# A two-layer recurrent network on one core: TensorE's steps in a loop, half 0's copy of c after h, and 64 columns in place of 96 in the first layer's matmuls

## The edit

TensorE's program for the first 60 of the 64 groups becomes a loop of 30 turns, each of 2 groups, or 8 steps; the last 4 groups stay unrolled. What a wait compares with in the loop is worked out from the loop's counter. The other engines stay unrolled. VectorE's copy of half 0's new c, which the next step reads, is issued after half 0's h instead of ahead of it. The first layer's matmuls stream the tile's own 64 columns, and the 32 zeroed columns ahead of its weights are gone, with the two memsets that filled them.

```diff
-SPARE = 32
-WIDE = SPARE + F
+LOOP_GROUPS = GROUPS - 2 * RING
@@
-        rnn_wx = sbuf("rnn_wx", [128, HALVES, SPARE + TILES * F])
-        rnn_wh = sbuf("rnn_wh", [128, HALVES, SPARE + TILES * F])
+        rnn_wx = sbuf("rnn_wx", [128, HALVES, TILES * F])
+        rnn_wh = sbuf("rnn_wh", [128, HALVES, TILES * F])
@@
-            nc.vector.memset(rnn_wx[:, :, 0:SPARE], 0.0).then_inc(rnn_w_zeroed, 1)
-            nc.vector.memset(rnn_wh[:, :, 0:SPARE], 0.0).then_inc(rnn_w_zeroed, 1)
@@
-                nc.vector.transpose(rnn_z, rnn_acc[:, SPARE:WIDE]).then_inc(rnn_z_turned, 1)
+                nc.vector.transpose(rnn_z, rnn_acc[:, 0:F]).then_inc(rnn_z_turned, 1)
@@
+                    make_h(0, t, p)
                     update(0, gates[0][:, IFG])
-                    make_h(0, t, p)
                     make_h(1, t, p)
@@
             def rnn_columns(w):
-                return lambda j: w[:, F * j:F * j + WIDE]
+                return lambda j: w[:, F * j:F * (j + 1)]
@@
-            for g in range(GROUPS):
+            with pe.Fori(0, LOOP_GROUPS // RING) as n:
+                for r in range(RING):
+                    period(n * RING + r, r)
+            for g in range(LOOP_GROUPS, GROUPS):
                 period(g, g % RING, rnn_steps=T - LEAD - g * PHASES, next_lstm=g + 1 < GROUPS)
```

More of the change, by code:

```diff
@@ L101, in two_layer_program @@
         slot_free = [sem(f"slot_free{r}") for r in range(RING)]
-        rnn_w_zeroed = sem("rnn_w_zeroed")
         parts_zeroed = sem("parts_zeroed")
@@ L152, in _ @@
             sp.dma_start(x_down[:, 0:FIRST_X], x[:, 0:FIRST_X]).then_inc(x_loaded, 16)
-            sp.dma_start(rnn_wx[:, :, SPARE:], rnn_wx_d).then_inc(rnn_wx_loaded, 16)
-            sp.dma_start(rnn_wh[:, :, SPARE:], rnn_wh_d).then_inc(rnn_wh_loaded, 16)
+            sp.dma_start(rnn_wx[:], rnn_wx_d).then_inc(rnn_wx_loaded, 16)
+            sp.dma_start(rnn_wh[:], rnn_wh_d).then_inc(rnn_wh_loaded, 16)
             sp.dma_start(lstm_wx[:], lstm_wx_d).then_inc(lstm_wx_loaded, 16)
@@ L511, in _ @@
             pe.wait_ge(x_loaded, 16)
-            pe.wait_ge(rnn_w_zeroed, 2)
             pe.wait_ge(rnn_wx_loaded, 16)
```

## The program it belongs to

```python
# layer 0, both layers start from h0 = cond; c0 = 0
h = tanh(x[:, t] @ Wx0 + b0 + h @ Wh0);   x1[:, t] = x[:, t] + h
# layer 1
z = x1[:, t] @ Wx1 + b1 + h @ Wh1;        ai, af, ao, ag = split(z, 4)
c = sigmoid(af) * c + sigmoid(ai) * tanh(ag)
h = sigmoid(ao) * tanh(c);                out[:, t] = x1[:, t] + h
```

## Where the time went without the edit

| | |
|---|---|
| median of 3 runs | 632.67 us (628.59 to 635.5) |
| profiled execution | 632.73 us |
| its span | 630.9 us |
| TensorE matmuls, busy | 488.7 us (77%), 21286 instructions |
| TensorE weight loads, busy | 416.2 us (66%), 21286 instructions |
| VectorE busy | 448.3 us (71%) |
| ScalarE busy | 366.2 us (58%) |
| GpSimd busy | 69.1 us (11%) |
| granted TensorE clock | full speed over the whole span |

### Its profile

The page is one execution under the profiler, slowest core; times in us unless marked ns, Lnnn a source line. Parts: engine busy times, 40 slices in busy tenths (PEclk is TensorE's granted clock), DMA queues, the critical chain, the costliest instruction groups (busy, mean ns, idle before and its releaser), DMA issues.

```text
span 630.9 us, 48609 instructions
## 1 busy us (share of the span) xinstructions
PE 488.7 (77%) x21286; PEld 416.2 (66%) x21286; DVE 448.3 (71%) x3111; ACT 366.2 (58%) x1795; POOL 69.1 (11%) x324
## 2 busy tenths in 40 slices
PE   7678877888778778777877877777777777777776
PEld 4667666767667667666766766666666666666664
DVE  5667767777767767776777777677667767666676
ACT  2556656656556556555656666556556556555563
POOL 1111111111011111111111111011010111111100
PEclk9999999999999999999999999999999999999999
DMA  8000000000000000000000000000000000000000
GB/s 278 30 7 9 10 7 8 10 8 9 8 7 10 8 7 10 8 7 9 10 7 9 9 7 9 10 7 9 9 8 9 9 7 10 7 9 9 7 9 7
DMA packets 11012, 9.94 MB, mean 16 GB/s; under 512 B 9632, under 2 KB 10416, under 8 KB 10416
## 3 DMA queue, kind: packets, MB, share of 16 engines
q1 hardware_dynamic: 10504, 6.83, 3.8%
q10 hardware_dynamic: 296, 0.01, 0.0%
HBM read 4.73 MB, written 2.10 MB: 11 GB/s over the span
## 4 chain that ended last, share of the span: by engine, by line
PE 45%; DVE 40%; issue 13%; DMA 1%; SPq 0%; ACT 0%
PE lstm_acc L426 40%; DVE gates L340 8%; DVE bank L325 7%; DVE o_z L330 6%; DVE terms L335 6%; DVE bank L340 6%; PE rnn_acc L426 5%; DVE lstm_z L325 5%; DVE lstm_h L351 3%; DMA lstm_wh<-lstm_wh_dram 1%; SPq L153 0%; DVE lstm_wh L315 0%; SPq L154 0%; SPq L155 0%; DVE rnn_z L310 0%
## 5 line engine op out<-in xcount | busy, mean ns | idle before, releaser
L426 PE MATMUL lstm_acc<-lstm_wh,lstm_h 128*8 128x96 f32 (+2 forms) x12288 | 299.6, 238 | 104.4 <-DVE lstm_h L351 80.2
L426 PEld LDWEIGHTS lstm_acc<-lstm_wh,lstm_h 128*8 128x8 f32 (+1 forms) x12288 | 243.1, 99 | 155.6 <-DVE lstm_h L351 117.5
L240 ACT ACTIVATE rnn_h<-rnn_z,rnn_b 128x8 f32<-128x8 f32 x512 | 126.0, 293 | 112.8 <-DVE rnn_z L310 112.8
L426 PE MATMUL rnn_acc<-rnn_wh,rnn_h 128*8 128x96 f32 (+3 forms) x4096 | 152.7, 247 | 15.3 <-issue 14.6
L325 DVE STREAM_TRANSPOSE bank<-lstm_acc 128x96 f32<-128x96 f32 x256 | 76.4, 298 | 98.7 <-PE lstm_acc L426 98.7
L426 PEld LDWEIGHTS rnn_acc<-rnn_wh,rnn_h 128*8 128x8 f32 (+3 forms) x4096 | 101.6, 100 | 24.6 <-issue 21.1
L184 POOL TENSOR_TENSOR x_in<-x_in,rnn_h 128x16 f32<-128x16 f32 x249 | 54.9, 220 | 530.1 <-ACT rnn_h L240 530.1
L426 PE MATMUL lstm_acc<-lstm_wx,x_in 128*32 128x96 f32 (+1 forms) x3072 | 93.3, 238 | 11.0 <-issue 10.9
L247 ACT ACTIVATE gates<-bank 128x24 f32<-128x24 f32 x256 | 48.7, 190 | 72.7 <-DVE bank L325 71.6
L426 PEld LDWEIGHTS lstm_acc<-lstm_wx,x_in 128*32 128x32 f32 x3072 | 77.7, 110 | 15.9 <-issue 15.2
L335 DVE SCALAR_TENSOR_TENSOR terms<-gates 128x16 f32<-128x16 f32 x512 | 86.0, 168 | 0.0
(11 more groups left out here) (35 smaller groups left out, 186.5 us busy)
## 6 DMA issues: line engine op xcount, KB each, us to landing
y_dram<-y_down SPq DMA_DIRECT2D x64, 32.0 KB, 1.5
x_down<-x_dram SPq DMA_DIRECT2D x1, 1888.0 KB, 10.2
lstm_wx<-lstm_wx_dram SPq DMA_DIRECT2D x1, 1024.0 KB, 7.5
lstm_wh<-lstm_wh_dram SPq DMA_DIRECT2D x1, 1024.0 KB, 9.2
rnn_wx<-rnn_wx_dram SPq DMA_DIRECT2D x1, 256.0 KB, 3.4
rnn_wh<-rnn_wh_dram SPq DMA_DIRECT2D x1, 256.0 KB, 3.2
x_down<-x_dram SPq DMA_DIRECT2D x1, 96.0 KB, 7.1
x_down<-x_dram SPq DMA_DIRECT2D x1, 64.0 KB, 2.1
```

What stands on the lines that cost most here:

```text
L240: nc.scalar.activation(rnn_h[:, (s + 1) % STEPS, k, cols(p + 1)], z[:, k, cols(p)], TANH, bias=rnn_b[:, k:k + 1]).then_inc(rnn_h_ready[k], 1)
L426: last = nc.tensor.matmul(acc[LANES * j:LANES * j + m, 0:moving.shape[-1]], stationary, moving, start=start, stop=True, skip_group_check=True,
```

## Expected

Bound: one recurrence, h through TensorE's products, transposes, gates and c to h again. 528 us (240 steps), 38 (16 steps), 16 (start and end) and 2 beside the span make 584; with jumps back about 592, range 575 to 655.

## Measured

Faster: a run takes 8.6% less time than it did.

The changed kernel takes 577.52 us (575.97 to 578.87, median of 4 runs), against 631.78 us of the kernel before in the same comparison: a ratio of 0.9138, with a 95% interval of 0.9082 to 0.9195. The profiled execution took 577.51 us, and its span is 575.7 us.

What follows compares the result with a forecast made beforehand.

Steps and rivals of the forecast that it cites:

- the gaps on TensorE: 56 us in which TensorE has its operands but does not start, read as code loading; the loop removes them in 240 steps.
- its other side: Strongest case for a slower kernel: code fetched again at every jump while TensorE stands, gaps kept, 683 us; chance of slower 0.26.
- 2.2 us for a step without a gap: Loop steps whose code stays on TensorE: 240 x 2.2 = 528 us, from two gap-free steps 2.18 us apart.
- the swap brings little: Half 0's h ahead of c's copy: little gain, since half 1's h, unmoved, limits the second half of the products.
- The narrower first-layer matmuls are off the path: First layer on TensorE: the shorter matmuls fall in time that TensorE has to spare; no size given.
- 0.3 us for each of 29 jumps back: Cost added for TensorE's jumps at the loop's end, a guess within the sizes of the present gaps.
- register arithmetic for the waits: Working out the loop's wait values on TensorE: should run while TensorE waits for h; no size given.
- the terms for the start, the end and the last 16 steps: Time outside the 240 steps: 16 steps at 2.4 = 38 us, start and end 16 us.
- The way to a slower kernel: At each of 29 jumps TensorE waits for code, 1.5 us per 32 KB; about 50 us added, 683 us; slower 0.26.

## Looking back

### Why the prediction was right

The kernel went from 631.8 to 577.5 us, and 592 us was predicted, in a range from 575 to 655; the measured time lies near the lower end. The main cause of the 54 us is that TensorE's unrolled program ran at the pace at which its code comes in, and that the loop of 8 steps keeps its 85 KB on the engine. Put on the kernel before by itself, the loop took 583.6 us against 637.9 us; with everything but the loop, the kernel took 637.5 us. Instruction transfers fell from 166 to 16, and the time in which TensorE stood with its operands ready from 54.3 to 4.8 us. The swap of half 0's h with the copy of c is worth 6 to 7 us on top of the loop. These do not add up to the 54 us exactly, since the kernel before took 631.8 us in one comparison and 637.9 us in the other.

- That the gaps on TensorE, 56 us of the chain, are code loading, and that they go: right, but what sets their size was left open. The prediction has the gaps come as often as the transfers, and its other side adds the jumps to them as if each crossing of a block had its gap. There were 110 gaps to 166 transfers. They are what is left of a pace of about 3.8 us for 256 instructions when the work in them takes less: with 16 more instructions a step, the unrolled kernel took 693.9 us in place of 637.5, 3.5 us for each further block, while the loop of 8 steps with the same instructions kept its turn of 17.3 us. With the work shortened (64 columns, earlier h), the unrolled kernel's gaps grew to 76.6 us and its time stayed. The sum did not depend on this: both readings give the same kernel without gaps.
- 2.2 us for a step without a gap, 240 of them: right but for the swap. A turn of 8 steps took 17.54 us without the swap, 2.19 us a step, and 17.32 us with it, 2.165 us a step. That is 8 us less over 240 steps, nearly all of it the swap's.
- That the swap brings little, since half 1's h, unmoved, limits the second half of the products: this step failed. With the order put back, a turn took 17.54 us and the kernel 583.9 us: the swap is worth 6 to 7 us. Half 0's h starts 0.04 us earlier behind its tanh, and 0.027 us of that arrives at the end of the step. Half 0's products come first and take about 0.30 us (an estimate, a third of the 0.9 us of the step's weight loads), while half 1's h, with the old order, was done 0.24 us behind their start. So there was a little room before half 1's h became the limit, and the swap uses most of it. Without the loop, the swap and the columns together were worth nothing that could be measured, since the code then sets the time.
- The narrower first-layer matmuls are off the path: right. The loop with 96 columns and no swap took 583.6 us, with 64 columns and no swap 583.9 us.
- 0.3 us for each of 29 jumps back, which the prediction called a guess: mis-sized. It measured nothing: intervals of 4 steps with and without a jump are both 8.66 us. The 9 us given for it and the 8 us of the steps make 17 us; 592 and 577.5 us are 14.5 us apart, so the terms for the start, the end and the last 16 steps were together 2 to 3 us too small.
- That register arithmetic for the waits runs while TensorE waits for h: no run isolates it, but nothing of it shows, as the products behind h take 0.73 to 0.75 us as before, and the steps without a gap take 2.17 to 2.22 us with the loop alone and in the unrolled kernel alike.
- The way to a slower kernel, code loaded again at each turn, 683 us, did not happen at 85 KB and did in a loop of 16 steps, 170 KB: 698.8 us, 189 transfers and a stand of 4.34 us at the jump. The prediction priced the stand at 1.5 us from a data transfer of 32 KB, a third of what it is, and 29 times 1.5 is 44 us and not the 50 us that it added. By the loop of 16 steps its case would have been some 720 to 760 us, an estimate: a turn there takes 42.9 us, 3.1 us more than 16 steps of the unrolled kernel (16 x 637.5 / 256), and has a stand of 4.3 us; 29 times either comes on top of the 632.7 us before. By the rule of the page Runtime: NRT & Kernel Launch of the Trainium skill, section Instruction fetch mechanics, that a taken branch outside the present two blocks forces a fetch, the 8-step loop would have stood at every jump; it did not, and the 16-step loop agrees with the rule for a target that is no longer held.

### What to carry to other kernels

Where TensorE shows gaps that end with "issue" at even distances, or at multiples of one distance, divide the span by the number of its instruction transfers. If that is near the distance of the gaps, it probably runs at the pace of its code. Then, as here, shortening its work or the critical path brings nothing until there are fewer instructions or a loop that stays; other engines were not tried. Choose the loop's body by what still stays: here 93 KB stayed, and 170 KB, which did not, was worse than no loop by 61 us (one run). Where between them the limit lies was not measured. Do this first and tune the rest afterwards, since the swap and the columns together measured nothing before it, and the swap 6 to 7 us after it.

### What the hardware showed that was not expected

- Code for TensorE came in at about 3.8 us for a block of 16 KB or 256 instructions (42572 matmuls and loads in 166 transfers), while the DMA engines were nearly idle: in the kernel before, 4% busy between 20 and 620 us, with all queues together. Why it is so slow, and whether more than one block is under way at a time, no run here shows.
- A jump back to code that stays cost nothing visible; one to code that was gone cost a stand of 4.34 us, a little more than one block at that pace.
- Behind that stand the clock was lower. Busy time by stretch in the loop of 16 steps (us from to, length, each engine's busy time and instructions, granted clock, DMA share, GB/s), during the stand, behind it, and later:

```profile
313.20:316.90 3.70, 0.00 (x0) 0.00 (x0) 0.32 (x3) 0.49 (x2) 0.22 (x1) 1.00 0.09 13
317.00:319.60 2.60, 2.23 (x76) 2.05 (x77) 1.47 (x9) 0.93 (x5) 0.00 (x0) 0.57 0.02 6
319.60:345.00 25.40, 19.18 (x920) 16.98 (x920) 18.86 (x129) 15.28 (x76) 2.96 (x14) 0.98 0.03 8
```

The granted clock was 0.57 in the 2.6 us behind the stand, near the lower of its two levels (1.2 GHz); behind the four stands that end at 59.45, 102.49, 359.90 and 402.71 us it was 0.50. The step's 48 matmuls took 1.60 us behind the stand at 317.00 in place of 1.07 us. The same showed with the additional matmuls in the loop of 8 steps, behind the gap of 2.86 us in its first turn: 0.52 from 17.9 to 20.5 us. In the profiled unrolled kernels, whose gaps behind the first 20 us are 1.7 us at most, the granted clock of the whole span was 0.997 or more.
